# Causal attention pairs on TensorE: the order of the masks, of the two products and of one wait, and lone units that get a partner

## The chip, the cores and the metric

The kernel runs on one core of one Trainium2 chip. The metric is the device time of one execution in microseconds (us). Before the change three runs took 2775.53, 2782.54 and 2785.36 us, so the median is 2782.54 us. A further, profiled execution took 2786.72 us; its trace spans 2784.2 us.

## The reference, cut to what matters

Two layers run one after the other on a tensor of 32 sequences of 256 tokens with 128 features. Each layer adds an attention branch and a second branch (a quantized matmul in the first layer, two blocks of windowed local attention with a gated feed-forward part in the second). The change touches only the two causal attentions, with 16 heads of width 8:

```python
logits = std_logits + plucker_bias * plucker_scale[None, :, None, None]   # first layer
causal = jnp.triu(jnp.ones((T, T), bool), 1)
logits = jnp.where(causal[None, None], -jnp.inf, logits)
attn = jax.nn.softmax(logits, axis=-1)
out = jnp.einsum('bhij,bhjd->bhid', attn, v)
...
att = jnp.einsum('bthd,bsd->bhts', q, k) * scale                          # second layer
att = jnp.where(causal[None, None], att, -jnp.inf)
att = jax.nn.softmax(att, axis=-1)
y = jnp.einsum('bhts,bsd->bthd', att, v).reshape(Bsz, Tlen, C)
```

## The kernel before

The kernel has two parts. The first, the causal pipeline, takes 64 items: item 0 to 31 are the sequences in the first layer, item 32 to 63 the same sequences in the second layer. The second part, the window pipeline, does the local attention and the feed-forward blocks, and begins on TensorE only when the last item has been added up (the wait for the semaphore `added` at 64). It is not changed.

Every attention score is computed twice. The natural product (queries times keys, tile `nat`) is there only for the maximum of each row, which VectorE takes (L1461, semaphore `max`). The maxima are transposed, and four DMAs on the SP queue put them into a spare row of the query tile `qT` (`maxima_in`, semaphore `neg`). The transposed product (keys times queries, tile `t_ps`) then holds score minus maximum, and ScalarE takes its exponential straight into `pT` (L1197, semaphore `e`). `pT` times the values (L781) gives the output of the heads.

An item's scores are cut into eight units, u = 0 to 7. Units 0 and 1 have 256 keys, units 2 and 3 have 192, units 4 and 5 have 128, units 6 and 7 have 64. A unit is four small bf16 matmuls (64 by 64 tiles of the array, L714) that write the causal mask into PSUM, and eight fp32 products (32 by 64 tiles, L721 for natural and L728 for transposed) that add to it. The trace lists an fp32 product as two instructions, so a unit has 16 of them, in four rounds of four that run beside one another.

The function `scores(u, n, has_queries, has_keys)` puts one natural unit of item n and one transposed unit of item n-2 (LAG = 2) together. They lie on different rows of the array: rp = u % 2 chooses the row half of the natural unit, kp = 1 - u % 2 that of the transposed one. So a pair can use all eight 32 by 64 tiles, a lone unit four of them. The natural product has two PSUM slots of two banks each, and waits only for the maximum two units back. The transposed product has one slot of two banks (`t_ps`), so its masks must wait until the exponential of the unit before has read the slot. Before the change both waits stand ahead of everything in the pair, and masks and products alternate, natural first.

The first two items have natural units only (nothing is two items behind them), and after item 63 the transposed units of items 62 and 63 are alone. These are the lone units: 16 natural ones at the start and 16 transposed ones at the end. Between them stand 496 pairs in the trace.

All engines' programs are written out in full, in the order of `causal_pipeline`: for each step, four segments, and in each segment the parts of the first and then of the second layer. TensorE's order in a step is given by the `step` function of `pe_causal`: between one unit and the next stands a piece of the front of a later item (transposes of tokens L818 and L822, heads L828, line points L834, values L842 and L846, transposes of heads L854; in the second layer L876 to L897) or of the end of an earlier one (L781, L791, L797, L803). An instruction waits in its engine's queue, and all behind it wait too. `carry` is a semaphore instruction on which the waits ahead of it are hung.

Of the kernel before, what the change touches and what calls it, by code (L numbers as in the profile page):

```python
# [27 lines left out]
W = P // R  # L28
# [35 lines left out]
def build(nc, ins, out, NB, phases=("A", "B", "C0", "D0", "C1", "D1"), debug=None):  # L64
    ctx = ExitStack()
    with ctx:
# [18 lines left out]
        def S(name):  # L85
            name = goes_on.get(name, (name,))[0]
            if name not in sems:
                sems[name] = ctx.enter_context(nc.semaphore(name))
            return sems[name]
# [5 lines left out]
        def seen(count):  # L95

            return not isinstance(count, int) or count > 0

        def carry(eng):


            eng.sem_inc(S("carried"), 1)
# [184 lines left out]
        def layer_of(n):  # L287
            return n // NB
# [3 lines left out]
        def query_bank(r):  # L292
            return query_ps[:, r]

        def key_bank(r):
            return key_ps[:, r % 2]

        def sp_causal(sp, layer):
# [24 lines left out]
            def maxima_in(n, m):  # L323

                sp.wait_ge(S("ntr"), n + 1)
                carry(sp)
                for j in range(2):
                    for half in range(2):
                        rows = QC * j + W * half
                        to = qT[ONE:P:W, n % QDEPTH, 2 * j:2 * j + 2].rearrange("p k (c h w) -> p (k c) h w", c=NC, h=2)  # L330
                        sp.dma_start(to[:, :, half], negmax_T[rows:rows + W]).then_inc(S("neg"), 16)
# [375 lines left out]
        def pe_causal(pe, layer):  # L707
# [3 lines left out]
            def mask(tile, columns, which, r, j):  # L711

                rows = slice(QC * (r // 2), QC * (r // 2) + QC)
                mm(tile[QC * j:QC * j + QC, columns[0]:columns[1]].rearrange("p (k s) -> p k s", k=2)[:, :, columns[2]:columns[2] + QC],  # L714
                   ident_bf[rows, rows], tri[rows, which], start=True, stop=False, skip_group_check=True,
                   tile_position=(QC * (r // 2), QC * j))

            def query_scores(u, n, r, j, k):

                c, g, keys = query_unit(u)[0], 2 * j + k, QC * (query_unit(u)[0] + 1)  # L720
                return mm(query_bank(r)[QC * j:QC * j + QC, keys * k:keys * k + keys], qT[W * r:W * r + W, n % QDEPTH, g, QC * c:QC * c + QC],  # L721
                          kT[W * r:W * r + W, n % QDEPTH, g if layer == 0 else 0, 0:keys], start=False, stop=True,
                          skip_group_check=True, tile_position=(W * r, QC * j))

            def key_scores(u, n, r, j, k):

                jc, g, qs = key_unit(u)[0], 2 * j + k, key_chunk(key_unit(u)[0])[0]
                return mm(key_bank(r)[QC * j:QC * j + QC, qs * k:qs * k + qs],  # L728
                          kT[W * r:W * r + W, n % QDEPTH, g if layer_of(n) == 0 else 0, QC * jc:QC * jc + QC],
                          qT[W * r:W * r + W, n % QDEPTH, g, QC * jc:T], start=False, stop=True,  # L730
                          skip_group_check=True, tile_position=(W * r, QC * j))

            def scores(u, n, has_queries, has_keys):

                old = n - LAG
                if has_queries:
                    if u == 0:
                        pe.wait_ge(S("q_out"), 2 * n + 2)
                        pe.wait_ge(S("k_out"), 2 * n + 2)
                    if seen(8 * n + u - QUERY_AHEAD):  # L740
                        pe.wait_ge(S("max"), 8 * n + u - QUERY_AHEAD)
                if has_keys:
                    if u == 0:
                        pe.wait_ge(S("neg"), 64 * (old + 1))
                    if seen(8 * old + u - KEY_AHEAD):
                        pe.wait_ge(S("e"), 8 * old + u - KEY_AHEAD)
                (c, rp), (jc, kp) = query_unit(u), key_unit(u)
                keys, qs = QC * (c + 1), key_chunk(jc)[0]
                carry(pe)
                for r in range(2):  # L750
                    for j in range(2):
                        if has_queries:
                            mask(query_bank(2 * rp + r), (0, 2 * keys, QC * c), 0, 2 * rp + r, j)
                        if has_keys:
                            mask(key_bank(2 * kp + r), (0, 2 * qs, 0), 1, 2 * kp + r, j)
                for k in range(2):
                    for r in range(2):
                        for j in range(2):
                            if has_queries:
                                last_q = query_scores(u, n, 2 * rp + r, j, k)  # L760
                            if has_keys:
                                last_k = key_scores(u, old, 2 * kp + r, j, k)
                if has_queries:
                    last_q.then_inc(S("nat"), 1)
                if has_keys:
                    last_k.then_inc(S("t"), 1)

            def values(c, n, m):
# [1152 lines left out]
```

## Time and profile before

| what | value |
|---|---|
| three runs | 2775.53, 2782.54, 2785.36 us |
| the profiled execution: its time, the span of its trace | 2786.72 us, 2784.2 us |
| TensorE (PE) busy | 2578.4 us, 93% of the span, 42498 matmul instructions |
| VectorE (DVE), ScalarE (ACT), GpSimd (POOL) busy | 65%, 59%, 46% |
| the chain that ended last | PE 78%, DMA 8%, ACT 7%, issue 4% |
| mean granted TensorE clock | 0.979 |

TensorE is the engine that the others wait for: ScalarE stands idle for 525.7 us in front of its exponentials for the transposed product, and VectorE for 330.9 us in front of its maxima for the natural one. A matmul's end is modelled in the trace, and matmuls overlap, so a busy TensorE is not one at its peak: starts say more than ends. The granted clock is 1.00 for 2.4 GHz and 0.50 for 1.2 GHz. The causal pipeline's scores run from 51.9 us to about 1273 us, the window pipeline from 1280 us to the end.

### The profile page before, as it was taken

What the parts mean: (1) busy time and instruction counts of PE and PEld (TensorE: products, weight loads), DVE (VectorE), ACT (ScalarE), POOL (GpSimd) and SP (SyncE); (2) the same over time, 40 slices, a digit from 0 to 9 for tenths busy, and PEclk for the clock granted to TensorE, in tenths of its full rate; (3) what the DMA queues carried; (4) which work ended last, traced back from release to release, by engine and by line L of the source; (5) the groups of instructions that cost most, each with busy time, mean ns of one, the idle gap of its engine ahead of it and who ended that gap; (6) DMA issues with size and microseconds to landing.
All of it is one profiled execution on the core that took longest, in us unless ns stands there. A gap on an engine that the chain in (4) does not pass through costs nothing.

```text
span 2784.2 us, 101487 instructions
## 1 busy us (share of the span) xinstructions
PE 2578.4 (93%) x42498; PEld 1775.8 (64%) x42498; DVE 1796.2 (65%) x3986; ACT 1633.7 (59%) x3364; POOL 1267.3 (46%) x941
## 2 busy tenths in 40 slices
PE   4999999998999999988999999989989999999899
PEld 3566666665556555554666666667756666666677
DVE  4677777763555555534777777766657777777566
ACT  1355555553545545544788777773358777777633
POOL 4444555440000000003777777753357777777444
PEclk9999999997999999987999999999999999999999
DMA  1000100000111111101111111113311111111143
GB/s 33 17 27 27 27 25 24 26 27 22 57 52 53 33 34 36 34 20 26 38 40 38 36 40 40 38 33 83 88 38 40 39 35 40 40 37 39 44 114 106
DMA packets 233941, 114.40 MB, mean 41 GB/s; under 512 B 90768, under 2 KB 223952, under 8 KB 233488
## 3 DMA queue, kind: packets, MB, share of 16 engines
q1 hardware_dynamic: 216080, 99.53, 13.9%
q10 hardware_dynamic: 17408, 8.39, 1.0%
q8 instruction: 338, 5.54, 0.9%
q14 instruction: 115, 0.94, 0.1%
HBM read 60.41 MB, written 29.36 MB: 32 GB/s over the span
## 4 chain that ended last, share of the span: by engine, by line
PE 78%; DMA 8%; ACT 7%; issue 4%; SPq 2%; POOL 1%; DVE 1%; ACTq 0%; DVEq 0%; POOLq 0%
PE nat L721 12%; DMA hs<-h_d 8%; PE bank L781 6%; PE nat L1023 5%; ACT wpT L1338 5%; PE nat L1009 5%; PE t_ps L1049 4%; PE nat L714 4%; PE bank L1049 4%; PE nat L1037 4%; PE nat L1000 4%; PE bank L854 3%; PE t_ps L728 3%; PE bank L897 3%; PE nat L1031 3%
## 5 line engine op out<-in xcount | busy, mean ns | idle before, releaser
L1197 ACT ACTIVATE pT<-t_ps 128x1024 f32<-128x1024 f32 (+3 forms) x512 | 360.2, 704 | 525.7 <-PE t_ps L728 525.7
L1461 DVE TENSOR_REDUCE negmax<-nat 128x4 f32<-128x1024 f32 (+3 forms) x512 | 418.8, 823 | 334.5 <-PE nat L721 330.9
L620 POOL TENSOR_TENSOR rot<-rot 128x512 f32<-128x512 f32 x256 | 323.6, 1275 | 316.5 <-DVE rot L1669 309.6
L728 PE MATMUL t_ps<-qT,kT 32*64 32x256 f32 (+1 forms) x8192 | 426.1, 316 | 2.3 <-issue 2.3
L721 PE MATMUL nat<-kT,qT 32*64 32x256 f32 (+1 forms) x8192 | 426.5, 317 | 0.4 <-issue 0.2
L1332 ACT ACTIVATE wprobs<-nat,wbias,q_rn 128x128 f32<-128x128 f32 x1024 | 371.2, 476 | 4.7 <-DVE wbias L1696 4.7
L552 POOL TENSOR_TENSOR rstd<-vare,neg_half 128x2 f32<-128x2 f32 x64 | 44.9, 701 | 620.6 <-DVE vare L1511 620.6
L721 PEld LDWEIGHTS nat<-kT,qT 32*64 32x64 f32 x8192 | 253.4, 135 | 63.1 <-issue 9.9
L728 PEld LDWEIGHTS t_ps<-qT,kT 32*64 32x64 f32 x8192 | 253.1, 135 | 7.1 <-issue 6.0
L1691 DVE TENSOR_REDUCE wnegmax<-nat 128x8 f32<-128x1024 f32 x128 | 155.9, 1218 | 116.9 <-PE nat L1000 116.9
L714 PE MATMUL nat<-tri,ident_bf 64*64 64x128 bf16 x2048 | 160.6, 229 | 59.7 <-issue 47.3
L714 PEld LDWEIGHTS nat<-tri,ident_bf 64*64 64x64 bf16 x2048 | 82.4, 106 | 204.3 <-issue 197.8
L781 PE MATMUL bank<-pT,v_blk 128*32 128x256 f32 (+3 forms) x4096 | 199.2, 315 | 0.9 <-ACT pT L1197 0.6
L1023 PEld LDWEIGHTS nat<-wv,wpT 128*64 128x64 f32 x4096 | 130.6, 138 | 101.1 <-ACT wpT L1338 101.1
L626 POOL TENSOR_TENSOR k_rn<-wss,neg_half 128x16 f32<-128x16 f32 x64 | 186.3, 2910 | 7.1
L641 POOL TENSOR_TENSOR q_rn<-wss,neg_half 128x16 f32<-128x16 f32 x64 | 186.3, 2911 | 6.9
L1411 ACT ACTIVATE gel<-nat,b 128x256 f32<-128x256 f32 (+1 forms) x192 | 76.2, 468 | 187.4 <-DVE hres L1788 179.4
L1023 PE MATMUL nat<-wv,wpT 128*64 128x65 f32 x4096 | 148.4, 225 | 33.8 <-ACT wpT L1338 33.8
L570 POOL TENSOR_TENSOR lrn<-lss,neg_half 128x32 f32<-128x32 f32 x32 | 174.1, 5442 | 8.4 <-DVE lss L1570 5.2
L714 PE MATMUL t_ps<-tri,ident_bf 64*64 64x128 bf16 x2048 | 160.3, 232 | 5.3 <-ACT pT L1197 5.1
L1350 ACT ACTIVATE sq<-t_ps 128x512 f32<-128x512 f32 x128 | 76.5, 597 | 140.4 <-PE t_ps L1049 140.4
L1684 DVE TENSOR_REDUCE wss<-sq 128x16 f32<-128x1024 f32 x128 | 154.7, 1208 | 0.0
(164 smaller groups left out, 5699.3 us busy)
## 6 DMA issues: line engine op xcount, KB each, us to landing
wv<-wv SPq DMA_DIRECT2D x128, 130.0 KB, 2.4
hx<-h_d SPq DMA_DIRECT2D x96, 128.0 KB, 2.8
x_d<-res SPq DMA_DIRECT2D x64, 128.0 KB, 2.7
h_d<-hy SPq DMA_DIRECT2D x64, 128.0 KB, 1.9
hs<-h_d SPq DMA_DIRECT2D x96, 64.0 KB
xt<-in_x SPq DMA_DIRECT2D x32, 128.0 KB, 2.2
qT<-negmax_T SPq DMA_DIRECT2D x256, 4.0 KB
xr<-in_x SPq DMA_DIRECT2D x32, 128.0 KB, 2.2
```

Of the source, the lines that this page charges most:

```text
L620: tt(rot[:, t, a], rot[:, t, a], rot2[:, t, a], ALU.add).then_inc(S(f"c_rs{t}{a}"), 1)
L626: tt(k_rn[:], wss[:, 1], neg_half[:, 0:NT * WH], ALU.pow).then_inc(S("c_krn"), 1)
L641: tt(q_rn[:, par].rearrange("p t h -> p (t h)"), wss[:, 0], neg_half[:, 0:NT * WH], ALU.pow).then_inc(S("c_rn"), 1)
L714: mm(tile[QC * j:QC * j + QC, columns[0]:columns[1]].rearrange("p (k s) -> p k s", k=2)[:, :, columns[2]:columns[2] + QC], ident_bf[rows, ...
L721: return mm(query_bank(r)[QC * j:QC * j + QC, keys * k:keys * k + keys], qT[W * r:W * r + W, n % QDEPTH, g, QC * c:QC * c + QC], kT[W * r: ...
L728: return mm(key_bank(r)[QC * j:QC * j + QC, qs * k:qs * k + qs], kT[W * r:W * r + W, n % QDEPTH, g if layer_of(n) == 0 else 0, QC * jc:QC ...
L781: last = mm(bank6[W * r:W * r + W, T * k + QC * jc:T * k + T], v_blk[:, n % QDEPTH, jc, r, k], pT[:, n % 2, at0:at0 + qs], start=(c == 0 a ...
L1023: last = mm(head_out(t)[WIN * j:WIN * j + WIN, r, hp], wpT[:, t, r, hp, WIN * j:WIN * j + WIN], wv[:, par, tokens, 2 * hp + r], start=True ...
L1049: mm(front_bank[k][:], hT[:, par, P * t:P * t + P], w3[:, layer, INNER * a:INNER * a + INNER], start=True, stop=True).then_inc(S(f"c_qk{t} ...
L1197: nc.scalar.activation(pT[:, n % 2, p0:p0 + 4 * qs].rearrange("p (r s) -> p r s", r=2), key_ps[:, :, 0:2 * qs], ACT.Exp).then_inc(S("e"), 1)
L1332: last = nc.scalar.activation(wprobs[:, t, r, hp], unit_ps[t][:, r, P * hp:P * hp + P], ACT.Exp, bias=wbias[:, t, r, hp:hp + 1], scale=q_r ...
L1461: v.tensor_reduce(negmax[:, 2 * rp:2 * rp + 2, :, c], query_ps[:, 2 * rp:2 * rp + 2, 0:2 * keys].rearrange("p r (k s) -> p r k s", k=2), a ...
```

## The change

In `scores` the pair's natural masks now come first, behind the wait for the natural slot alone. Then comes the wait for the transposed slot (and, in an item's first unit, for the maxima), hung on a `carry` of its own, then the transposed masks, and then the products, transposed first in each couple. The alternation of products stays.

A lone unit now gets the item's own other kind beside it. At the start the transposed product of the same item n (without maxima in `qT` yet) is written into `t_ps`, where nothing reads it; a new semaphore `beside` counts these units, and each waits for the one before. At the end the natural product of the old item is computed again into `nat`, where nothing reads it either. The SP queue's DMAs of maxima for items 0 and 1 also wait for `beside`, since they write into `qT`, which the added products read. That adds 32 x 4 mask matmuls and 32 x 8 products (512 in the trace's count).

```diff
             def maxima_in(n, m):
                 sp.wait_ge(S("ntr"), n + 1)
+                if n < LAG:
+                    sp.wait_ge(S("beside"), 8 * n + 8)
...
             def scores(u, n, has_queries, has_keys):
-                old = n - LAG
+                old = n - LAG if has_keys else n
+                new = n if has_queries else old
                 if has_queries:
                     ...
                     if seen(8 * n + u - QUERY_AHEAD):
                         pe.wait_ge(S("max"), 8 * n + u - QUERY_AHEAD)
-                if has_keys:
-                    if u == 0:
-                        pe.wait_ge(S("neg"), 64 * (old + 1))
-                    if seen(8 * old + u - KEY_AHEAD):
-                        pe.wait_ge(S("e"), 8 * old + u - KEY_AHEAD)
+                elif u == 0:
+                    pe.wait_ge(S("max"), 8 * 2 * NB)
+                if not has_keys and seen(8 * n + u):
+                    pe.wait_ge(S("beside"), 8 * n + u)
                 carry(pe)
                 for r in range(2):
                     for j in range(2):
-                        if has_queries:
-                            mask(query_bank(2 * rp + r), (0, 2 * keys, QC * c), 0, 2 * rp + r, j)
-                        if has_keys:
-                            mask(key_bank(2 * kp + r), (0, 2 * qs, 0), 1, 2 * kp + r, j)
+                        mask(query_bank(2 * rp + r), (0, 2 * keys, QC * c), 0, 2 * rp + r, j)
+                if has_keys:
+                    if 8 * old + u == 0:
+                        pe.wait_ge(S("beside"), 8 * LAG)
+                    if u == 0:
+                        pe.wait_ge(S("neg"), 64 * (old + 1))
+                    if seen(8 * old + u - KEY_AHEAD):
+                        pe.wait_ge(S("e"), 8 * old + u - KEY_AHEAD)
+                carry(pe)
+                for r in range(2):
+                    for j in range(2):
+                        mask(key_bank(2 * kp + r), (0, 2 * qs, 0), 1, 2 * kp + r, j)
                 for k in range(2):
                     for r in range(2):
                         for j in range(2):
-                            if has_queries:
-                                last_q = query_scores(u, n, 2 * rp + r, j, k)
-                            if has_keys:
-                                last_k = key_scores(u, old, 2 * kp + r, j, k)
+                            last_k = key_scores(u, old, 2 * kp + r, j, k)
+                            last_q = query_scores(u, new, 2 * rp + r, j, k)
...
```

The second unit of a paired item on TensorE, before. `nat` is the natural PSUM tile, `t_ps` the transposed one, `bank` one of the other two banks, and the names in brackets are the semaphores that the row waits for:

```order
L822 MATMUL bank<-ident_bf,xq 128x128 x2
L714 MATMUL nat<-tri,ident_bf 64x2x64 [waits max,e]
L714 MATMUL t_ps<-tri,ident_bf 64x2x64
L714 MATMUL nat<-tri,ident_bf 64x2x64
L714 MATMUL t_ps<-tri,ident_bf 64x2x64
L714 MATMUL nat<-tri,ident_bf 64x2x64
L714 MATMUL t_ps<-tri,ident_bf 64x2x64
L714 MATMUL nat<-tri,ident_bf 64x2x64
L714 MATMUL t_ps<-tri,ident_bf 64x2x64
L721 MATMUL nat<-kT,qT 64x256
L728 MATMUL t_ps<-qT,kT 64x256
```

The same unit in the changed kernel, whose lines are numbered anew (L714 is now L716, L721 is L723, L728 is L730):

```order
L835 MATMUL bank<-ident_bf,xq 128x128 x2
L716 MATMUL nat<-tri,ident_bf 64x2x64 [waits max]
L716 MATMUL nat<-tri,ident_bf 64x2x64 x3
L716 MATMUL t_ps<-tri,ident_bf 64x2x64 [waits e]
L716 MATMUL t_ps<-tri,ident_bf 64x2x64 x3
L730 MATMUL t_ps<-qT,kT 64x256
L723 MATMUL nat<-kT,qT 64x256
```

The eight masks are the same, but stand in two groups of four with the wait for the exponential between them, and each group uses one row half of the array. The wait for the maximum and the wait for the exponential are now each alone on their semaphore instruction, where one instruction held both.

A lone natural unit at the start (item 0, unit 1), before:

```order
L822 MATMUL bank<-ident_bf,xq 128x128 x2
L714 MATMUL nat<-tri,ident_bf 64x2x64 x4
L721 MATMUL nat<-kT,qT 64x256 x8
L828 MATMUL bank<-w_qk,xnT 128x256 [waits xT]
```

The same place in the changed kernel:

```order
L835 MATMUL bank<-ident_bf,xq 128x128 x2
L716 MATMUL nat<-tri,ident_bf 64x2x64 [waits beside]
L716 MATMUL nat<-tri,ident_bf 64x2x64 x3
L716 MATMUL t_ps<-tri,ident_bf 64x2x64 x4
L730 MATMUL t_ps<-qT,kT 64x256
L723 MATMUL nat<-kT,qT 64x256
L730 MATMUL t_ps<-qT,kT 64x256
```

Four masks and eight products into `t_ps` have come in, on the row half that stood empty.

## Rows read from the trace of the kernel before

**Rows 1.** The page's slices: granted TensorE clock, in tenths, in 40 equal slices.
```profile
PEclk9999999997999999987999999999999999999999
```

**Rows 2.** Stretches: length, busy us (count) of PE, PEld, DVE, ACT, POOL; clock, DMA.
```profile
51.90:99.00 47.10, 45.27 (x412) 27.43 (x413) 24.86 (x64) 8.25 (x18) 16.48 (x13) 1.00 0.03 7
103.00:645.50 542.50, 510.02 (x12940) 341.89 (x12944) 388.70 (x1023) 296.44 (x553) 259.86 (x201) 1.00 0.09 25
645.50:679.70 34.20, 31.91 (x496) 17.53 (x503) 11.13 (x28) 10.01 (x18) 2.25 (x4) 0.50 0.08 22
...
1236.00:1271.50 35.50, 31.89 (x370) 17.47 (x362) 1.70 (x5) 9.67 (x15) 0.00 (x0) 0.50 0.06 16
```

**Rows 3.** The natural product by form, 50 to 100 us: busy us, mean ns of one.
```profile
L721 PE MATMUL nat<-kT,qT 32*64 32x256 f32 x72 | 9.1, 644 | 0.0
```

**Rows 4.** The natural product by form, 645.5 to 679.7 us.
```profile
L721 PE MATMUL nat<-kT,qT 32*64 32x256 f32 x32 | 4.0, 642 | 0.0
```

**Rows 5.** The same form, 110 to 160 us.
```profile
L721 PE MATMUL nat<-kT,qT 32*64 32x256 f32 x96 | 6.7, 387 | 0.0
```

**Rows 6.** Timeline (start us, length, what) of one exponential-released pair and its like before.
```profile
431.77 0.21 PE L714 MATMUL nat<-tri,ident_bf 64*64 64x128 bf16 x1 [0.34 <-issue]
...
448.80 1.02 ACT L1197 ACTIVATE pT<-t_ps 128x1024 f32<-128x1024 f32 x1 [1.10 <-PE t_ps L728]
449.92 0.21 PE L714 MATMUL nat<-tri,ident_bf 64*64 64x128 bf16 x1 [0.34 <-issue]
449.97 0.21 PE L714 MATMUL nat<-tri,ident_bf 64*64 64x128 bf16 x1
450.15 0.42 PE L721 MATMUL nat<-kT,qT 32*64 32x256 f32 x1
```

**Rows 7.** Masks of the first and the last pair that an exponential releases.
```profile
102.64 0.28 PE L714 MATMUL nat<-tri,ident_bf 64*64 64x128 bf16 x1 [0.42 <-issue]
1228.65 0.21 PE L714 MATMUL nat<-tri,ident_bf 64*64 64x128 bf16 x1 [0.63 <-issue]
```

**Rows 8.** Timeline of a pair that TensorE itself reaches late.
```profile
442.29 0.60 ACT L1197 ACTIVATE pT<-t_ps 128x512 f32<-128x512 f32 x1 [0.68 <-PE t_ps L728]
443.46 0.24 PE L714 MATMUL nat<-tri,ident_bf 64*64 64x128 bf16 x1
443.54 0.22 PE L714 MATMUL nat<-tri,ident_bf 64*64 64x128 bf16 x1
```

**Rows 9.** Timeline of the lone start, with idle time before in brackets.
```profile
51.91 0.42 PE L714 MATMUL nat<-tri,ident_bf 64*64 64x128 bf16 x4 [0.72 <-issue]
75.47 0.42 PE L714 MATMUL nat<-tri,ident_bf 64*64 64x128 bf16 x4 [0.72 <-issue]
...
88.70 0.39 PE L846 MATMUL bank<-w_int,xqT 128*128 128x128 bf16 x2
89.03 0.42 PE L714 MATMUL nat<-tri,ident_bf 64*64 64x128 bf16 x4
...
90.70 1.09 PE L854 MATMUL bank<-ident,qa 128*128 128x128 f32 x4 [0.19 <-DVE ffn L1582]
...
99.02 0.28 PE L714 MATMUL nat<-tri,ident_bf 64*64 64x128 bf16 x1 [0.72 <-issue]
```

**Rows 10.** Timeline of a lone transposed unit at full clock.
```profile
1231.70 1.02 ACT L1197 ACTIVATE pT<-t_ps 128x1024 f32<-128x1024 f32 x1 [0.67 <-PE t_ps L728]
1232.87 0.30 PE L714 MATMUL t_ps<-tri,ident_bf 64*64 64x128 bf16 x4 [0.65 <-ACT pT L1197]
1233.10 1.09 PE L728 MATMUL t_ps<-qT,kT 32*64 32x256 f32 x16
1234.12 0.44 PE L797 MATMUL bank<-ident,heads_out 128*128 128x128 f32 x2
```

**Rows 11.** Timeline of a lone transposed unit at the end.
```profile
1254.35 0.42 PE L714 MATMUL t_ps<-tri,ident_bf 64*64 64x128 bf16 x4 [0.19 <-ACT pT L1197]
1256.61 0.69 PE L797 MATMUL bank<-ident,heads_out 128*128 128x128 f32 x2
```

More of the change, by code:

```diff
@@ L721, in query_scores @@
                 return mm(query_bank(r)[QC * j:QC * j + QC, keys * k:keys * k + keys], qT[W * r:W * r + W, n % QDEPTH, g, QC * c:QC * c + QC],
-                          kT[W * r:W * r + W, n % QDEPTH, g if layer == 0 else 0, 0:keys], start=False, stop=True,
+                          kT[W * r:W * r + W, n % QDEPTH, g if layer_of(n) == 0 else 0, 0:keys], start=False, stop=True,
                           skip_group_check=True, tile_position=(W * r, QC * j))
@@ L758, in scores @@
                         for j in range(2):
-                            if has_queries:
-                                last_q = query_scores(u, n, 2 * rp + r, j, k)
-                            if has_keys:
-                                last_k = key_scores(u, old, 2 * kp + r, j, k)
-                if has_queries:
+                            last_k = key_scores(u, old, 2 * kp + r, j, k)
+                            last_q = query_scores(u, new, 2 * rp + r, j, k)
+                if not has_keys:
                     last_q.then_inc(S("nat"), 1)
-                if has_keys:
+                    last_k.then_inc(S("beside"), 1)
+                else:
+                    if has_queries:
+                        last_q.then_inc(S("nat"), 1)
                     last_k.then_inc(S("t"), 1)
```

## The prediction

> **What bounds the kernel now.** I read the page's slices first, then busy time by stretch, then timelines of single units. The slices show a TensorE clock near its full 10 tenths except at two places [rows 1]; the stretches say where: 0.50, which is 1.2 GHz, from 645.5 to 679.7 us and from 1236.0 to 1271.5 us [rows 2]. The first of the two is full of pairs (it is where the first layer hands over to the second), the other is the lone end. For 51.9 to 99.0 us, the lone start, the same view prints 1.00, and there it must not be believed: a natural product of 256 keys takes 644 ns there [rows 3], as long as the 642 ns of the paired one at a clock of 0.50 [rows 4], and 387 ns as soon as pairs run [rows 5]. So TensorE runs all 16 lone units of the start at 1.2 GHz, and all but the first few of the end.
>
> In all these stretches TensorE is what is waited for: it is busy for 45.27 of 47.10 us at the start, 510.02 of 542.50 us in the first layer's pairs, 31.89 of 35.50 us at the end, and no other engine comes near [rows 2]. Within the pairs there are two kinds of unit. In the first kind TensorE waits for the exponential of the unit before: it ends at 449.82 us and the first mask starts at 449.92, 0.10 us later [rows 6]. I counted these by the distance between the end of the last exponential and the first mask: 215 of the 496 pairs, from 102.64 to 1228.65 us [rows 7]. In the other 281 the exponential is long done (ended at 442.89, masks at 443.46 us) and the array, or rarely a copy, is late [rows 8]. Both kinds are links of one chain, since TensorE takes everything in order, and what a unit loses or gains goes into the total.
>
> **The change, step by step.**
>
> *The lone start.* The added products lie on the empty row half, so they cost no rounds: paired and lone products of 256 take 642 and 644 ns at 1.2 GHz [rows 3, 4]. The clock is the point. It came up between the first pair at 99.02 us [rows 9] and 110 us [rows 5], after 47 us in which TensorE was busy for 96% of the time, but with its units on one row half only [rows 2]. Making every unit a pair should bring it up near the first ones, at some 57 us. At 2.4 GHz a product takes 387/644 = 0.60 of the time [rows 3, 5]. 45.27 us busy times 0.60 is 27.2; the 1.8 us of idle stay; each unit gets a later mask group (below, 0.065 us, 16 times, 1.0 us). One wait is new: L854's queries wait for ScalarE's and VectorE's work on the values, 1.6 us from the end of L846 (89.09) to 90.70 us, covered but for 0.19 us by the unit from 89.03 us on, 1.5 us long, which will be 0.9 [rows 9]; so some 0.7 us in each of the two steps. Together 31.4 us for what took 47.1. But the first 5 us still run at 1.2 GHz, which gives back 2 us, and the first pair, at 99 to 103 us, gains 1.5. Sum: 47.1 - 31.4 - 2.0 + 1.5 = 15 us saved. The wait for the unit before (`beside`) is covered by the front pieces between units; uncovered it would cost some 0.2 us in 15 units, 3 us. The SP queue's new wait ends when TensorE finishes unit 7, ahead of the maximum that it waited for anyway; behind it stand two loads that nobody needs soon. Bounds: 0 (the clock doesn't rise) to 18 us (no new wait, at once).
>
> *The lone end.* Full clock throughout would take 0.40 off 31.89 us busy, 12.8 us [rows 2]. One unit checks it: from masks to the next piece 2.26 us at 1.2 GHz (1254.35 to 1256.61) and 1.25 us at 2.4 (1232.87 to 1234.12) [rows 10, 11]. The natural partner's masks fall into the wait for the exponential; interleaving adds 0.03 us to each of 16 units, 0.4 us. The rest of ScalarE's part doesn't shrink. I take 12.5 - 0.4 = 12 us saved, with bounds of 0 and 13.
>
> *Pairs that the exponential releases (215).* Before, one semaphore instruction held both waits and masks followed 0.10 us behind the exponential [rows 6]. Now the wait for `e` is alone on its instruction in seven of eight units. The trace has such a wait at the lone end: exponential ends at 1232.72, masks at 1232.87 us, 0.145 us [rows 10]. From first mask to first product it is 0.23 us there, with four masks, and 0.23 to 0.24 with eight [rows 6, 10], so taking four masks out of the way gains nothing: both groups are two rounds deep, and the product waits for the last. Transposed first gives the last transposed product 7 ns twice (it leads the couple, and the group). Net 0.045 - 0.014 = 0.03 us later per unit, 215 x 0.032 = 6.9 us lost. Bounds: a gain of 3 us (only the 7 ns twice) to a loss of 10.
>
> *Pairs that TensorE reaches late (281).* Before, natural and transposed masks ran beside each other in two rounds, the second 0.05 us (449.92, 449.97) to 0.08 us (443.46, 443.54) after the first [rows 6, 8]. Matmuls start in program order. Now the two natural rounds come first, on one row half, and the transposed pair of rounds can begin only when the second natural round has begun: three steps instead of two. That puts 0.05 to 0.08 us on each, and nothing covers it, since the array is what is late. 281 x 0.065 = 18.3 us lost; bounds 0 (the transposed masks slip in beside) and 281 x 0.08 = 22.5.
>
> The window pipeline isn't touched. Sum: -15 - 12 + 6.9 + 18.3 = -1.8 us. Against the profiled execution's 2786.7 us that is 2785; that execution stands 4.2 us above the median of 2782.5, and since the stretch at 1.2 GHz from 645.5 us, with pairs in it, can be longer or shorter from run to run, I carry the difference over to the median: **2781 us**.
>
> **The rivals.** *The middle is free.* If the transposed masks slip beside the natural ones and a wait alone costs no more than one of two, only the ends are left: 2782.5 - 27 - 3 = 2752 to 2755 us. For it: 0.145 against 0.10 us may belong to lone units and not to waits alone. Against it: in every pair that I looked at the starts of masks keep program order, and the second round waits for the first.
>
> *The clock does not follow.* If pairing in itself doesn't bring the clock up, the ends save nothing, the middle still costs its 25 us and the later mask groups at 1.2 GHz another 2: 2782.5 + 27 = 2809 us, slower. It decides if fewer than about 25 us come from the ends. For it stands the handover at 645.5 us: 34 us at 0.50 with pairs in all of it and TensorE busy for 31.91 us [rows 2, 4]. Against it: the clock rose within 11 us of the first pair and fell within 8 us of the last one [rows 2, 5, 7], and the 1.1 ms between are nearly all at full clock. The Trainium skill (TensorE: Matmul & The Clock Gate, Part 1: The HAM clock gate) says that the gate is set by how busy the engine has recently been. Taken as busy time this speaks against the change: the lone start was 96% busy and yet at 1.2 GHz, and a partner on idle tiles adds no busy time, so by that rule the result would be this rival's 2809 us. This trace doesn't agree with the rule so read: at like busy shares of 94 to 96% it shows 1.2 GHz with units on one row half, and 2.4 GHz with units on both.
>
> *One end only.* The handover stretch shows that a half-speed state can outlast pairs. If that happens at the start for its whole length, the sum is -12 + 25 = +13: 2796 us. If the pairs' late kind costs only half, 0.03 us, it is 2772.
>
> **How the numbers follow.** I give the forecast 0.52, with its own range of 2770 to 2792 us; the free middle 0.25; the clock that doesn't follow 0.09; one end only 0.06; half the price 0.08. About 0.3%, 8.3 us, is what can be told from no change here: below 2774.2 is faster, above 2790.8 slower. Faster: 0.25 + 0.08 + 0.07 of the forecast's low side = 0.40. Slower: 0.09 + 0.06 + 0.03 = 0.18. The same: 0.42. The range 2752 to 2796 us leaves out the clock that doesn't follow, and something at both edges.
>
> **What would show it.** In the profile after, the natural product of 256 between 60 and 99 us at 387 and not 644 ns, the first step of 23.6 us [rows 9] at about 16, and the lone end at clock 1.00 show the ends right. In a pair like that at 443 us, a first product 0.30 us and not 0.24 behind the first mask shows the third round; transposed masks 0.145 us behind the exponential show the dearer wait, 0.10 or less show it wrong. The step of the first layer's pairs, 18.15 us (431.77 to 449.92), should be about 18.5 [rows 6]. If it is still 18.15, the middle is free and I am wrong by its 25 us; if products between 60 and 99 us still take 644 ns, the clock didn't follow.

## The result, and the profile after

The changed kernel is faster by about 1%, and the prediction was wrong. On one chip, in alternation, it took 2750.73 us (median of four runs, 2737.98 to 2754.64) against 2779.03 us before (2771.61 to 2785.36): ratio 0.9891, 95% interval 0.9849 to 0.9934. Forecast were 2781 us and a range of 2752 to 2796 us. On a second chip the same kernel came to a ratio of 0.9907 (0.9882 to 0.9932). The profiled execution spans 2750.2 us, 34.0 less than before.

The ends did what was predicted. These are the stretches of the changed kernel (length, busy us and count of PE, PEld, DVE, ACT and POOL, then granted clock and DMA), the first being the lone start, the fourth nearly all of the lone end [rows 2]:

```profile
51.90:85.60 33.70, 30.18 (x736) 20.05 (x736) 23.98 (x64) 8.26 (x18) 14.23 (x13) 1.00 0.04 11
90.00:614.00 524.00, 509.50 (x12557) 344.89 (x12555) 379.81 (x1003) 291.19 (x537) 257.71 (x198) 1.00 0.09 26
631.00:655.00 24.00, 21.73 (x346) 11.65 (x344) 7.18 (x18) 5.92 (x10) 2.16 (x3) 0.50 0.05 14
1216.00:1249.00 33.00, 25.96 (x712) 16.53 (x712) 2.97 (x9) 12.02 (x20) 0.16 (x1) 1.00 0.07 19
```

The lone start is 33.7 us long where it was 47.1. Again the clock column says 1.00 for all of it, and again the products say more. By form, from 52.4 to 57 us and from 60 to 85 us:

```profile
L730 PE MATMUL t_ps<-qT,kT 32*64 32x256 f32 x32 | 4.0, 642 | 0.0
```
```profile
L730 PE MATMUL t_ps<-qT,kT 32*64 32x256 f32 x32 | 2.2, 387 | 0.0
L723 PE MATMUL nat<-kT,qT 32*64 32x256 f32 x32 | 2.2, 387 | 0.0
```

So TensorE's clock goes from 1.2 to 2.4 GHz after the second paired unit, between 57 and 58 us, instead of after 99 us [rows 3 to 5]. At the other end it stays at 2.4 GHz up to the last scores, which end at 1243.5 us.

Now the middle. A pair that TensorE reaches late, in the changed kernel (compare [rows 8]):

```profile
405.96 0.81 ACT L1210 ACTIVATE pT<-t_ps 128x768 f32<-128x768 f32 x1 [0.77 <-PE t_ps L730]
...
407.64 0.24 PE L716 MATMUL nat<-tri,ident_bf 64*64 64x128 bf16 x2
407.65 0.24 PE L716 MATMUL t_ps<-tri,ident_bf 64*64 64x128 bf16 x2
407.72 0.22 PE L716 MATMUL nat<-tri,ident_bf 64*64 64x128 bf16 x2
407.73 0.22 PE L716 MATMUL t_ps<-tri,ident_bf 64*64 64x128 bf16 x2
407.88 0.32 PE L730 MATMUL t_ps<-qT,kT 32*64 32x128 f32 x1
```

In the program four natural masks stand ahead of four transposed ones. In the array two transposed masks start at 407.65, before the second two natural ones at 407.72 us. There is no third round, and the product comes 0.24 us behind the first mask, as before (0.23 us, 449.92 to 450.15 [rows 6]; medians over the pairs that TensorE reaches late 0.243 and 0.236 us). It is no single case: in 251 of the 496 pairs a transposed mask starts ahead of a natural one that stands before it in the program.

A pair that the exponential releases, with the row of the product before that exponential (compare [rows 6]):

```profile
418.48 0.42 PE L730 MATMUL t_ps<-qT,kT 32*64 32x256 f32 x1
...
419.69 1.02 ACT L1210 ACTIVATE pT<-t_ps 128x1024 f32<-128x1024 f32 x1 [1.05 <-PE t_ps L730]
...
420.76 0.30 PE L716 MATMUL nat<-tri,ident_bf 64*64 64x128 bf16 x4
420.86 0.30 PE L716 MATMUL t_ps<-tri,ident_bf 64*64 64x128 bf16 x4
...
421.09 0.37 PE L730 MATMUL t_ps<-qT,kT 32*64 32x192 f32 x1
```

The same link before, one unit after the pair of [rows 6], whose first product started at 450.15 us:

```profile
451.41 1.02 ACT L1197 ACTIVATE pT<-t_ps 128x1024 f32<-128x1024 f32 x1 [1.05 <-PE t_ps L728]
...
452.53 0.21 PE L714 MATMUL nat<-tri,ident_bf 64*64 64x128 bf16 x1
...
452.77 0.37 PE L721 MATMUL nat<-kT,qT 32*64 32x192 f32 x1
```

From first product to next first product it is 2.61 us in one and 2.62 in the other, but made up differently. After: 1.21 us to the exponential, 1.02 of it, 0.15 to the transposed masks, 0.23 to the product. Before: 1.26, 1.02, 0.10 and 0.24. The separate wait costs its 0.045 us, as predicted; the exponential starts 0.043 us sooner, three times what was predicted for leading twice by 7 ns.

One place got slower that the prediction didn't name: unit 0 of an item in the first layer.

```profile
433.90 0.30 PE L716 MATMUL nat<-tri,ident_bf 64*64 64x128 bf16 x4 [0.33 <-issue]
434.05 0.30 PE L716 MATMUL t_ps<-tri,ident_bf 64*64 64x128 bf16 x4
434.28 0.42 PE L730 MATMUL t_ps<-qT,kT 32*64 32x256 f32 x1
```

and the same place before:

```profile
447.31 0.21 PE L714 MATMUL nat<-tri,ident_bf 64*64 64x128 bf16 x1 [0.29 <-ACT kT L1264]
...
447.54 0.42 PE L721 MATMUL nat<-kT,qT 32*64 32x256 f32 x1
```

Here no exponential is awaited (the last one ended 0.82 us before the masks); what comes last is ScalarE's copy of the keys into `kT`, which releases the first mask 0.10 us later in both kernels. The second semaphore instruction, with the waits for `neg` and `e`, comes behind the natural masks, and the transposed ones start 0.15 us after them: 0.38 us from first mask to product instead of 0.23. In 25 such units the 0.15 us is the same but for one, so it is hardly the landing of a DMA that they wait for.

Two tables, worked out from the starts and ends in the traces, carry the comparison from here on. The first gives lengths in us: lone start (first product of the first item's unit 0 to that of the first pair), the pairs of items 2 to 29, the handover of the layers (items 30 to 34), the pairs of items 35 to 63, the lone end up to the last addition, and the window pipeline. The kernels of the experiments are in it too.

| profiled kernel | start | pairs 2–29 | handover | pairs 35–63 | end | windows | span |
|---|---|---|---|---|---|---|---|
| before | 47.1 | 512.6 | 105.7 | 512.8 | 49.0 | 1504.7 | 2784.2 |
| changed | 33.5 | 514.1 | 101.6 | 510.3 | 36.9 | 1501.4 | 2750.2 |
| changed_again | 33.5 | 514.2 | 101.7 | 510.0 | 36.5 | 1497.8 | 2746.2 |
| ends_only | 33.0 | 512.2 | 104.8 | 511.9 | 37.6 | 1500.4 | 2752.1 |
| middle_only | 47.3 | 516.2 | 101.6 | 512.4 | 48.6 | 1507.7 | 2786.1 |
| masks_only | 47.3 | 519.1 | 101.4 | 514.8 | 49.5 | 1500.7 | 2784.9 |
| first_only | 47.1 | 508.5 | 106.0 | 504.6 | 48.5 | 1506.3 | 2773.2 |
| start_only | 33.1 | 507.3 | 104.7 | 503.9 | 48.6 | 1499.1 | 2749.1 |
| end_only | 47.1 | 508.3 | 101.0 | 503.1 | 37.2 | 1496.3 | 2745.2 |
| best | 32.6 | 507.7 | 106.9 | 506.2 | 37.4 | 1505.6 | 2748.7 |
| best_again | 32.2 | 507.4 | 94.4 | 503.7 | 37.2 | 1499.8 | 2726.9 |
| grouped | 31.8 | 507.6 | 103.6 | 504.3 | 37.0 | 1498.1 | 2734.7 |

The second gives, in us, the median distance from a unit's first product to the next unit's, for units 0 to 7 in layer 1 (items 4 to 28), with the sum of the eight; then the same sum in layer 2 (items 35 to 59).

| kernel | 0 | 1 | 2 | 3 | 4 | 5 | 6 | 7 | sum | layer 2 |
|---|---|---|---|---|---|---|---|---|---|---|
| before | 2.611 | 2.611 | 2.184 | 2.905 | 1.758 | 2.233 | 1.813 | 2.031 | 18.146 | 17.355 |
| changed | 2.612 | 2.607 | 2.180 | 2.913 | 1.754 | 2.240 | 1.820 | 2.175 | 18.301 | 17.356 |
| masks_only | 2.650 | 2.649 | 2.223 | 2.912 | 1.796 | 2.239 | 1.820 | 2.175 | 18.464 | 17.523 |
| first_only | 2.574 | 2.569 | 2.160 | 2.905 | 1.715 | 2.233 | 1.814 | 2.031 | 18.001 | 17.181 |
| grouped | 2.580 | 2.575 | 2.167 | 2.913 | 1.722 | 2.239 | 1.820 | 2.038 | 18.054 | 17.238 |

By what moves between the rows, units 0, 1, 2 and 4 are followed by a pair that the exponential releases, 3, 5, 6 and 7 by one that TensorE reaches late. The changed kernel agrees with before in seven of eight to 8 ns, and unit 7 stands out by 0.144 us. Medians leave out the few units in each profile that something else holds up; the mean step of these items is 18.28 us before and 18.37 changed in layer 1, 17.73 and 17.65 in layer 2. The sums below go by medians, which hold for the code and not for one execution.

### The profile page after: what moved, and what is told of

It reads as the page before. It is cut to its first block and busy times, and to the rows that moved or that the text cites. A ratio compares the mean times of both kernels' runs of the same rounds, so it can differ in the third digit from the quotient of the medians.

```text
span 2750.2 us, 103234 instructions
## 1 busy us (share of the span) xinstructions
PE 2580.0 (94%) x43138; PEld 1789.5 (65%) x43138; DVE 1798.5 (65%) x3986; ACT 1637.3 (60%) x3364; POOL 1267.5 (46%) x941
## 3 DMA queue, kind: packets, MB, share of 16 engines
q1 hardware_dynamic: 216080, 99.53, 14.1%
## 5 line engine op out<-in xcount | busy, mean ns | idle before, releaser
L1210 ACT ACTIVATE pT<-t_ps 128x1024 f32<-128x1024 f32 (+3 forms) x512 | 360.3, 704 | 504.3 <-PE t_ps L730 500.0
L730 PE MATMUL t_ps<-qT,kT 32*64 32x256 f32 (+3 forms) x8448 | 431.7, 311 | 1.9 <-issue 1.9
L723 PE MATMUL nat<-kT,qT 32*64 32x256 f32 (+3 forms) x8448 | 431.5, 311 | 0.8 <-issue 0.6
L730 PEld LDWEIGHTS t_ps<-qT,kT 32*64 32x64 f32 x8448 | 257.5, 132 | 62.5 <-issue 6.1
L723 PEld LDWEIGHTS nat<-kT,qT 32*64 32x64 f32 x8448 | 257.2, 132 | 3.8 <-issue 3.7
L794 PE MATMUL bank<-pT,v_blk 128*32 128x256 f32 (+3 forms) x4096 | 192.9, 308 | 0.5 <-ACT pT L1210 0.5
L716 PE MATMUL t_ps<-tri,ident_bf 64*64 64x128 bf16 x2112 | 159.8, 226 | 22.6 <-ACT pT L1210 16.3
L716 PE MATMUL nat<-tri,ident_bf 64*64 64x128 bf16 x2112 | 159.3, 229 | 12.4 <-issue 9.8
L716 PEld LDWEIGHTS nat<-tri,ident_bf 64*64 64x64 bf16 x2112 | 74.2, 105 | 147.7 <-issue 137.0
```

The costliest lines, as they stand in the source:

```text
L794: last = mm(bank6[W * r:W * r + W, T * k + QC * jc:T * k + T], v_blk[:, n % QDEPTH, jc, r, k], pT[:, n % 2, at0:at0 + qs], start=(c == 0 a ...
L1210: nc.scalar.activation(pT[:, n % 2, p0:p0 + 4 * qs].rearrange("p (r s) -> p r s", r=2), key_ps[:, :, 0:2 * qs], ACT.Exp).then_inc(S("e"), 1)
```

## The experiments

All of them compute the full result. They are built from one version of `scores` with switches: partners at the start and at the end, both waits joint as before or apart, masks alternating or in groups, and which product leads. The diffs are cut and simplified. "Before" always ran beside them on the same chip. Differences in us stand here either as ratio times before or between the medians; the two disagree by up to 2 us.

The first diff goes from the changed kernel to the waits and masks of ends_only:

```diff
 natural_waits()                       # q_out, k_out, max
-carry(pe)                             # changed: waits apart
-masks(natural); transposed_waits(); carry(pe); masks(transposed)
+transposed_waits(); carry(pe)         # as before: joint wait,
+masks(both, alternating)              # alternating masks
```

**ends_only**: joint waits, alternating masks and natural product first, as before; partners as in the change.

> Partners for the lone units, pairs exactly as before the change (both waits on one instruction, masks and products alternating, natural first). Theory A (the whole gain is the two ends, the middle of the change is worth nothing or a little less): 27 us below the kernel before, some 2752 us, and the step of the first layer's pairs stays at 18.15 us. Theory B (the ends gave the forecast 27 us only by chance of one trace, and the reordered pairs gave a part of it): 10 to 18 us below, with the lone start less than 13 us shorter.

2761.48 us, ratio 0.9928 (0.9906 to 0.9949). The start takes 33.0 and the end 37.6 us, as in the changed kernel, and the per-unit medians are those of before. The ends are worth 14.1 and 11.4 us by the stretches; over the whole runs 20 us were seen, in an interval of 14 to 26. So theory A is right on the stretches and the step, while its 27 us in all lie just outside the interval, and by the total alone theory B's upper edge of 18 us would do as well. The clock accounts for much of the gap: twice (1 - mean clock) times the span, the time at half clock, is 102 us on average in the runs of before and 77 us in those of ends_only, where 67 would be left if only the 35 us of the lone end [rows 2] went. Ten us more at half clock are an estimated 5 us of time.

**middle_only**: the changed masks, waits and order of products; lone units alone.

> The changed order of masks, waits and products in the pairs, lone units alone as before the change. Theory A: the step of the first layer's pairs goes from 18.15 to 18.30 us, all of it between units 7 and 0; 4 us slower than before in all, about 2783 us. My forecast before the result: 25 us slower, 2804 us. Theory B: 5 to 10 us faster than before.

2787.6 us, ratio 1.0016 (1.0002 to 1.003). The middle costs 4.5 us and not 25. The per-unit medians are those of the changed kernel, with the 0.144 us behind unit 7; 28 times 0.155 us is 4.3 us, near the 4.5 measured (interval 0.6 to 8).

**first_only**: of the change only the order of the two products.

```diff
-last_q = query_scores(...)
-last_k = key_scores(...)
+last_k = key_scores(...)
+last_q = query_scores(...)
```

> Only one edit: the transposed product comes first in each couple; both waits and the alternating masks as before, lone units alone. Theory A (the second-last of the two signalling products is told of 35 ns earlier than the last, beside the 7 ns of its place): the exponential starts 43 ns sooner behind the first product (1.209 for 1.252 us at 256 keys), the maximum 43 ns later, 43 ns less on each of 215 units, 9 us faster, 2770 us. My forecast before the result: 14 ns a unit, 3 us faster. Theory C (the earlier start belongs to the masks' order): start at 1.25 us, time as before.

2773.99 us, ratio 0.997 (0.9955 to 0.9984), 8 to 9 us faster, as theory A has it; the 3 us of my forecast and theory C lie outside the interval. Units 0, 1 and 4 are 0.037 to 0.043 us shorter, unit 2 0.024; the late ones stay. By the table that is 0.145 us a step in layer 1 and 0.174 in layer 2: 28 x 0.145 + 30 x 0.174 = 9.3 us.

**best**: the above with partners at both ends; what the parts so far point to.

> Partners for the lone units and the transposed product first, but both waits on one instruction ahead of alternating masks as before. Theory A: the ends' 27 us and the 9 us of the earlier exponential, without the dearer wait: 2779 - 36 = 2743 us, some 8 to 12 us below the changed kernel, the first layer's step at 17.98 us. Rival: the gain per unit is lost elsewhere in the step, and it is no faster than the changed kernel, 2751 us.

2746.05 us against 2783.03, ratio 0.9868 (0.9845 to 0.9891): 37 us, where 36 were expected. The first layer's step is 18.00 us, as theory A has it. By the total alone the rival's 2751 us is not excluded, since it lies within the interval too.

**changed_again**, **masks_only**, **start_only** and **end_only** ran together on another chip. masks_only is middle_only with the natural product leading again; the other two are best with the partners of one end taken out.

> The changed kernel once more, beside its parts. Theory (the ends give back 26.5 us; in the middle the dearer lone wait, +0.045 us a unit, is just outweighed by the transposed product's 0.043 us lead, and what remains is the change from unit 7 to unit 0 in the first layer, +0.15 us in 28 steps, 4 us): time = before - 26.5 + 4 to 5 = 22 us less, ratio 0.992; step of the first layer 18.30 us, distance from unit 7's to the next unit 0's first product 2.175 us. Rival (the 28 us measured at first were real and ends and middle do not add up): 28 to 34 us less, ratio 0.988 to 0.990.

2750.38 us against 2775.37, ratio 0.9907 (0.9882 to 0.9932): 25 to 26 us. The step and unit 7 are as the theory says, but the interval holds both its 0.992 and the rival's 0.990. The two were not told apart.

> Natural masks ahead of a separate wait, as in the change, but the natural product still leads each couple; no partners. Theory (the separate wait costs +0.045 us, nothing gives it back): a unit of 256 keys after such a unit goes from 2.611 to 2.65 us, in the first layer's step four to six such units, so the step goes from 18.15 us to 18.45-18.55 and the second layer's from 17.52 to 17.70; in all some 215 x 0.045 = 9.7 us plus 4 us at the change from unit 7 to unit 0: 12 to 16 us slower, ratio 1.0045 to 1.006. Rival (the order of the products does not matter and the separate wait costs nothing in the chain): as the changed order without partners, ratio 1.0016, step 18.30.

2789.17 us, ratio 1.0057 (1.004 to 1.0073), 14 to 16 us slower. The rival's 1.0016 lies outside. The step is 18.464 us and a unit of 256 keys 2.650, both as expected; the second layer's step grew by 0.17 us. 28 x 0.318 + 30 x 0.168 is 13.9 us, within the interval. The link shows it in plain rows (the product ahead of it started at 455.08 us):

```profile
456.33 1.02 ACT L1232 ACTIVATE pT<-t_ps 128x1024 f32<-128x1024 f32 x1 [1.09 <-PE t_ps L731]
457.36 0.30 PE L717 MATMUL nat<-tri,ident_bf 64*64 64x128 bf16 x4
457.50 0.30 PE L717 MATMUL t_ps<-tri,ident_bf 64*64 64x128 bf16 x4
457.73 0.37 PE L724 MATMUL nat<-kT,qT 32*64 32x192 f32 x1
```

1.25 us to the exponential, as before, and 0.15 from its end to the transposed masks: the dear wait without the lead that repaid it. The other corner of the square is best_again, whose product started at 431.75 us:

```profile
432.96 1.02 ACT L1232 ACTIVATE pT<-t_ps 128x1024 f32<-128x1024 f32 x1 [1.01 <-PE t_ps L731]
...
434.08 0.21 PE L717 MATMUL nat<-tri,ident_bf 64*64 64x128 bf16 x1
...
434.31 0.37 PE L731 MATMUL t_ps<-qT,kT 32*64 32x192 f32 x1
```

1.21 and 0.10: the lead with the cheap wait. The four links are 2.62 (before), 2.65 (wait apart), 2.56 (lead alone) and 2.61 us (both).

> Transposed product first, masks and waits as before, partners only for the two items at the start. Theory (terms add up): start 14 us less, transposed first 10 us less: 24 us less than before, ratio 0.9915; the lone start takes 32.5 to 33.5 us and the lone end 48.5. Rival (the end's partners also change the clock elsewhere): the lone end or the window part takes another time than without any partners.

2749.29 us, ratio 0.9899 (0.9876 to 0.9923), 28 us faster, where 24 were expected and lie within the interval. Lone start 33.1, lone end 48.6 us.

> Transposed product first, masks and waits as before, partners only for the two items at the end. Theory (terms add up): end 11 to 12 us less, transposed first 10 us less: 21 to 22 us less than before, ratio 0.9925; lone start 47.1 us, lone end 37.4. Rival (a high clock at the start is needed for something later, or partners at the end collide with the window part's first loads): the first layer's pairs begin slower than 508 us, or the window part takes more than 1506 us.

2751.43 us, ratio 0.9912 (0.9888 to 0.9936), 24 us faster, where 21 to 22 were expected and lie within it. Lone start 47.1, lone end 37.2 us. Each end stands alone, and what else differs between the two is no more than the own spread of the handover and of the window pipeline (below).

**grouped**, **best_again**, **item0** and **twice** ran on a third chip.

> As the best version so far (both waits on one semaphore instruction, transposed product first, partners at both ends), but the four natural masks stand ahead of the four transposed ones, without a wait between them. Theory (the array starts masks on the free row half out of program order, so two groups are no deeper than alternating masks): first mask to first product stays at 0.23 to 0.24 us, first layer's step 18.0 to 18.15 us, time equal to the best version within 3 us. Rival (the prediction's third round): 0.30 us from first mask to first product in pairs that TensorE reaches late, step +0.065 us in some five of eight units, 18 us slower than the best version.

```diff
-masks(both, alternating)
+masks(natural)
+masks(transposed)
```

2736.52 us, ratio 0.9867 (0.9842 to 0.9892), against best_again's 2732.72 us and 0.9857 (0.9832 to 0.9882) on the same chip. Every unit is 6 to 8 ns longer, and no more: 496 x 0.007 is 3.5 us, near the 3.8 us between the medians, which the intervals alone would not tell from none. From first mask to first product it is 0.243 us, and in 494 of the 496 pairs a transposed mask starts ahead of an older natural one. A late pair of grouped:

```profile
438.42 0.24 PE L717 MATMUL nat<-tri,ident_bf 64*64 64x128 bf16 x2
438.44 0.24 PE L717 MATMUL t_ps<-tri,ident_bf 64*64 64x128 bf16 x2
438.50 0.22 PE L717 MATMUL nat<-tri,ident_bf 64*64 64x128 bf16 x2
438.52 0.22 PE L717 MATMUL t_ps<-tri,ident_bf 64*64 64x128 bf16 x2
```

The rounds slip beside one another, with no semaphore between the groups too. The prediction's third round is ruled out.

> The version with both waits on one semaphore instruction, alternating masks, transposed product first and partners at both ends, on the chip of the other three. By the theory 35 to 37 us less than before (14 at the start, 12 at the end, 9 to 10 in the middle), ratio 0.987. Rival (its first ratio was favoured by its chip, and the joint waits give nothing over the change): 0.990, as the changed kernel.

It repeats on another chip: 39 us less than before between the medians. The rival's 0.990 lies outside the interval. Between this version and the changed kernel the intervals touch (0.9882), while the per-unit medians put the worth of joint waits and alternating masks at 0.300 us a step in layer 1 and 0.175 us in layer 2 (first_only against changed), 13.6 us in all; the ratios' middles, 0.9857 to 0.9868 and 0.9891 to 0.9907, lie 6 to 14 us apart. The two never ran on the same chip, so the totals alone don't show that this version is the faster one; the per-unit medians do.

> As the best version, but only item 0's eight lone units at the start have a partner; item 1's are lone again. Theory (the clock follows what the array has lately been used for): products at 387 ns while item 0's pairs run, and back to 644 ns some units into item 1; the lone start takes some 38 to 41 us. Rival (only the rise needs pairs; once up, the clock stays up as long as the array is busy): 387 ns throughout item 1, lone start 33 us.

```diff
-START = 2
+START = 1        # items at the start that get a partner
```

2739.37 us (one run); the lone start is 34.0 us long. Both theories were wrong in part. Item 1's lone units begin at 69.89 us. Stretches from the first product to the end of item 0, and on:

```profile
74.00:82.00 8.00, 6.95 (x126) 4.83 (x126) 7.35 (x26) 2.31 (x5) 2.30 (x4) 0.98 0.06 17
82.00:95.70 13.70, 12.60 (x162) 7.32 (x158) 6.26 (x13) 3.79 (x7) 6.85 (x3) 0.52 0.08 22
95.70:103.00 7.30, 6.72 (x175) 4.46 (x178) 6.22 (x19) 4.49 (x9) 2.33 (x4) 1.00 0.01 2
```

The clock stays high for 12 us of lone units, falls at 82 us, and is low for 13.7 us, into the first pairs (these begin at 86.3 us), up to 95.7 us. So the clock did fall with units on one row half, but late enough that item 1 lost only 1.0 us against the 15.33 us of best_again, and item 2 lost 3.3 us (21.3 us for 18.0).

> Transposed product first, waits and masks as before, no partners; at the start each lone unit's natural products are computed twice in a row on the same row half (masks, products, masks, products; the second set overwrites the first). Theory (the clock wants both row halves used at once; more matmuls on the same half don't count): products at 644 ns through the whole lone start, which takes 47 us plus 16 more sets of products, some 75 to 80 us; the first layer's pairs bring the clock up as before. Rival (the clock follows the amount of matmul work, and 96% busy was just too little): products at 387 ns soon after the start, lone start 45 to 50 us.

```diff
+if not has_keys:
+    for k, r, j: query_scores(u, n, 2 * rp + r, j, k)
+    masks(natural)                     # and once more, over it
```

2787.35 us (one run). The stretch of the doubled lone start, and its natural products from 52.3 to 120 us:

```profile
52.30:125.00 72.70, 71.26 (x746) 41.79 (x752) 24.60 (x64) 8.27 (x18) 17.87 (x13) 1.00 0.02 5
```
```profile
L724 PE MATMUL nat<-kT,qT 32*64 32x256 f32 x128 | 15.8, 642 | 0.0
```

72 us of matmuls at 98% busy, and the clock never rose. The first pair starts at 124.82 us; its 256-key products still take 642 ns, the 192-key ones behind them, by 131 to 137 us, 336 ns, which is 2.4 GHz. In the same place the changed kernel did the same number of products in pairs, and got the high clock within 6 us. So neither TensorE's busy share nor the number of products decides it here; what differs is that two units run at once on the two row halves. Whether it is the halves, or only that more products run at once, these runs don't tell. Nor do pairs alone keep the clock up: in the handover before the change, nine pairs start within the 34 us at half clock, with TensorE busy for 31.91 us [rows 2].

## Why the prediction was wrong, by its own steps

*The lone start* was right: 13.6 us by the stretches (15 forecast), with the clock up between 57 and 58 us. Item 0's step, for which about 16 us was forecast, took 17.8 us with its first 5 us at 1.2 GHz; item 1's took 15.64 us (70.25 to 85.89).

*The lone end* was right: 12.1 us by the stretches (12 forecast).

*Pairs that the exponential releases* were mis-sized. The 0.045 us for a wait alone on its semaphore instruction is shown, by the changed kernel's rows and by masks_only. It is not the price of a second instruction: at the lone end of end_only and best_again, where masks alternate behind one instruction with the wait for `e` alone, they start 0.146 to 0.149 us behind the exponential. "Transposed first gives the last transposed product 7 ns twice" is wrong: its signal comes 0.043 us earlier, as first_only shows with nothing else changed. I had counted starts in the array only; when of two products the earlier one signals, something else is saved too, and the trace doesn't say what. In exchange the maximum starts later (1.21 us from the first product before, 1.25 after), and first_only's gain shows that this costs less than the lead brings. Net -0.004 us a unit instead of +0.03: 6.9 us of forecast loss gone.

*Pairs that TensorE reaches late* is the step that failed, and the largest: 18.3 us. "Matmuls start in program order" was its premise. It had been read off pairs whose masks alternate by row half in the program. There neither half is free ahead of the other, so the trace of before could not tell program order from any other. The changed kernel and grouped show masks on the free row half starting ahead of older ones on the busy half. There is no third round, and what the grouping costs is 6 to 8 ns a unit instead of 65.

*Not foreseen* was unit 0 in layer 1: 0.144 us, 28 times, 4 us. There the copy into `kT` is what comes last, and behind it one semaphore instruction is now followed by a second, which nothing covers.

By the table of units the middle costs 28 x 0.155 = 4.3 us, all of it in layer 1 (0.001 us a step in layer 2). The forecast's sum with this in place is -13.6 - 12.1 + 4.3 = -21.4 us. Measured were -28 us on one chip and -25 on the other, each with an interval that holds -21 (-18 to -42, and -19 to -33). The 4 to 7 us between are not accounted for, and the sum alone would have given about 2761 us, within the range; that 2750.73 us came out below it is in part chance. The rival "the middle is free" had 2752 to 2755 us and was the right one to weigh higher; it would have been so for another reason than it gave, since the wait alone does cost more than one of two.

What stays open: the handover of the layers. It has a stretch at half clock in all profiles but best_again's, 34 us before [rows 2] and 24 us after. In best_again the same place reads

```profile
625.00:660.00 35.00, 30.39 (x788) 19.00 (x788) 17.88 (x42) 15.81 (x29) 2.86 (x4) 1.00 0.11 29
```

(in twice the stretch is only 3.4 us long). best and best_again are the same kernel, and their handovers took 106.9 and 94.4 us. The four profiles with waits apart show 101.4 to 101.7 us, the others mostly 103 to 107, but end_only 101.0. One profile of each can't settle whether the changed masks shorten that stretch or whether it is chance, but the mean clock that every execution lists says something: the time at half clock, taken from it as above, is 102 us on average in 23 executions of before and 110 us in 12 of middle_only, and on the next chip 104 us in 17 of before and 112 us in 12 of masks_only, with standard errors of 3 to 4 us. Over a whole execution the changed masks and waits don't shorten it. The window pipeline, the same code in all, also took from 1496.3 to 1507.7 us. These two are why a sum of parts can't be checked to better than some 10 us. Why the lead is worth 0.043 us, and how much of 0.144 us is the semaphore instruction itself, wasn't tried.

## What to carry to other kernels

Pairing a lone unit with useless work on idle tiles can pay: here it bought 13.6 and 12.1 us of clock, and cost no rounds. Splitting a wait so that independent work goes ahead of it bought nothing here, since that work lay beside the rest anyway, and the second semaphore instruction cost 0.045 us a unit and 0.144 us at a place where nothing was awaited. The version that keeps one joint wait, lets the product lead whose reader is on the path, and pairs the lone units takes 37 and 39 us less than before (ratios 0.9868 and 0.9857), and by its per-unit medians it is ahead of the changed kernel too. Before building a term on the order in which instructions start, look for a place in the trace where that order could have come out otherwise.

## What the runs showed of the hardware that I had not expected

- Matmuls start out of program order when they lie on different row halves: transposed masks at 407.65 us, natural ones that stand ahead of them in the program at 407.72 us; so it is in 251 of the changed kernel's 496 pairs and in 494 of grouped's.
- Of two products that end a unit side by side, the signal of the leading one reaches its reader 0.043 us sooner than it would as the trailing one (exponential 1.21 instead of 1.25 us behind the first product), although the starts differ by 7 ns. The maximum behaves the same way, the other way round: 1.21 us where the natural product leads, 1.25 where it trails.
- TensorE at 98% busy for 72 us on one row half stayed at 1.2 GHz (twice); pairs on both halves brought 2.4 GHz within 6 us (changed kernel), yet nine pairs within 34 us of the handover stayed at 1.2 GHz (before). Once up, the clock outlasted item 0's pairs by 12 us (item0). The Trainium skill (TensorE: Matmul & The Clock Gate, Part 1: The HAM clock gate) lets the gate follow how busy the engine has been; read as busy time, twice speaks against it.
- A semaphore instruction with the one wait for `e` let masks start 0.145 us behind the exponential, one that also held the long-fulfilled wait for `max` 0.10 us behind.
